# Ranks of the second sparse product by four columns, and sums added one group later

### What does this kernel compute?

```python
src, dst = edge_index
edge_w = dinv[src] * dinv[dst] * (src != dst)
def spmm(h):
    agg = segment_sum(h[src] * edge_w[:, None], dst, num_segments=12500)
    return agg + self_w[:, None] * h
h = spmm(x @ W1 + b1)
h = relu(batch_norm(h))
h = spmm(h @ W2 + b2)             # the second sparse product
x = layernorm(x + h)
# then attention: scores per edge, a softmax over the edges of one source node,
# weighted sums of v[col] by source node
```

### What was edited?

Turned tiles, comparisons, masks and look-ups go by four columns instead of two. The multiply-reduce of each column becomes one product over four columns and one reduce. ScalarE's two copies of a turned group are made in different steps of the loop. The results of a group of four in a sparse product are added to the node tiles during the next group, between VectorE's other operations; this part holds for both products.

```diff
@@ vector_end_step of the first product @@
+            def vector_end_step(self, dve, i, k, add_earlier):
+                if k % 4 == 1:
+                    for m in range(4):
+                        add_earlier(m)
...
@@ class Ranks @@
-            PAIRS, NEXTS = 4, 4
+            QUAD, RINGS, NEXTS = 4, 2, 4
...
-                self.hot_hi, self.hot_lo = tmp("hot_hi", [P, 2, P, HALF], BF16), tmp("hot_lo", [P, 2, P, HALF], BF16)
-                self.earlier = tmp("earlier", [P, 2, 2 * P], BF16)
-                self.lo_t, self.lo_t_bf = tmp("lo_t", [P, self.PAIRS, 2 * P]), tmp("lo_t_bf", [P, self.PAIRS, 2 * P], BF16)
+                self.lows_ready, self.highs_ready, self.turned, self.turns_kept, self.alike_ready, self.earlier_ready, self.counted, self.next_ready, self.found, self.multiplied, self.picked = (
+                    sem(n) for n in ("lows_ready", "highs_ready", "turned", "turns_kept", "alike_ready", "earlier_ready", "counted", "next_ready", "found", "multiplied", "picked"))
+                self.hot_hi, self.hot_lo = tmp("hot_hi", [P, 2, NT, HALF], BF16), tmp("hot_lo", [P, 2, P, HALF], BF16)
+                self.earlier = tmp("earlier", [P, 2, self.QUAD * P], BF16)
+                self.lo_t, self.lo_t_bf = tmp("lo_t", [P, self.RINGS, self.QUAD * P]), tmp("lo_t_bf", [P, 2, self.QUAD * P], BF16)
                 self.next_slot = tmp("next_slot", [P, self.NEXTS, NT])
-                self.junk = tmp("junk", [P, 2, NT])
+                self.products = tmp("products", [P, self.QUAD, NT])
                 self.slot = tmp("slot", [P, 2, HALF])
                 self.turned_bank, self.found_in, self.running, self.alike = bank[0], [bank[1], bank[2]], bank[3], alike_bank
...
             def keep_earlier(self, dve, u, b):
 
                 dve.wait_ge(self.alike_ready, u + 1)
-                need(dve, self.found, 2 * (u - 1))
-                nc.vector.scalar_tensor_tensor(self.earlier[:, b % 2, :], not_before[:, :, :].rearrange("p a b -> p (a b)"), 1.0, self.alike[:, 0:2 * P],
+                need(dve, self.found, (u - 1) * self.QUAD)
+                nc.vector.scalar_tensor_tensor(self.earlier[:, b % 2, :], not_before[:, :, :].rearrange("p a b -> p (a b)"), 1.0, self.alike[:, :],
                                                ALU.add, ALU.mult).then_inc(self.earlier_ready, 1)
...
             def found_at(self, k):
-                return self.found_in[k // 2 % 2][:, k % 2 * NT:(k % 2 + 1) * NT]
-
-            def pick_pair(self, dve, i, k):
-
-                c, h = i * TURN + k, k // HALF
-                dve.wait_ge(self.found, c + 2)
-                need(dve, self.picked, c)
-                for m in (k, k + 1):
-                    last = nc.vector.tensor_tensor_reduce(out=self.junk[:, m % 2, :], in0=self.found_at(m), in1=self.hot(self.hot_hi, m, NT),
-                                                          scale=1.0, scalar=0.0, op0=ALU.mult, op1=ALU.add,
-                                                          accum_out=self.slot[:, h, m % HALF:m % HALF + 1])
-                last.then_inc(self.picked, 2)
-                self.keep_earlier(dve, i * (TURN // 2) + k // 2 + 2, k // 2 + 2)
-
-            def turn_pair(self, pe, u, half, k):
+                at = k % self.QUAD * NT
+                return self.found_in[k // self.QUAD % 2][:, at:at + NT]
+
+            def quad_step(self, dve, i, k, add_earlier):
+
+                quad = i * (TURN // self.QUAD) + k // self.QUAD
+                if k % self.QUAD == 1:
+                    add_earlier(0)
+                    self.keep_earlier(dve, quad + 1, k // self.QUAD + 1)
+                    add_earlier(1)
+                if k % self.QUAD < self.QUAD - 1:
+                    return
+                c, h, at = i * TURN + k, k // HALF, k % HALF - (self.QUAD - 1)
+                add_earlier(2)
+                dve.wait_ge(self.found, c + 1)
+                highs = self.hot_hi[:, h, :, at:at + self.QUAD].rearrange("p n k -> p k n")
+                looked_up = self.found_in[k // self.QUAD % 2][:, 0:self.QUAD * NT].rearrange("p (k n) -> p k n", n=NT)
+                nc.vector.tensor_tensor(self.products[:, :, :], looked_up, highs, ALU.mult).then_inc(self.multiplied, 1)
+                add_earlier(3)
+                dve.wait_ge(self.multiplied, quad + 1)
+                nc.vector.tensor_reduce(self.slot[:, h, at:at + self.QUAD], self.products[:, :, :], AX.X, ALU.add).then_inc(self.picked, self.QUAD)
+
+            def turn_quad(self, pe, u, half, k):
 
                 if k % HALF == 0:
                     pe.wait_ge(self.lows_ready, half + 1)
                 need(pe, self.turns_kept, 2 * u)
-                for m in range(2):
+                for m in range(self.QUAD):
                     last = nc.tensor.matmul(self.turned_bank[:, m * P:(m + 1) * P], self.hot(self.hot_lo, k + m, P), ident_bf[:, :],
                                             start=True, stop=True)
                 last.then_inc(self.turned, 1)
 
-            def compare_pair(self, pe, u, b):
-
-                pe.wait_ge(self.turns_kept, 2 * u + 2)
+            def compare_quad(self, pe, u, b):
+
+                pe.wait_ge(self.turns_kept, 2 * u + 1)
                 need(pe, self.earlier_ready, u)
-                for m in range(2):
-                    one = self.lo_t_bf[:, b % self.PAIRS, m * P:(m + 1) * P]
+                for m in range(self.QUAD):
+                    one = self.lo_t_bf[:, b % 2, m * P:(m + 1) * P]
                     last = nc.tensor.matmul(self.alike[:, m * P:(m + 1) * P], one, one, start=True, stop=True)
                 last.then_inc(self.alike_ready, 1)
...
             def tensor_start(self, pe):
                 nc.tensor.matmul(self.running[:, 0:NT], self.base[:, :], ident[0:NT, 0:NT], start=True, stop=True).then_inc(self.counted, 1)
-                self.turn_pair(pe, 0, 0, 0)
-                self.turn_pair(pe, 1, 0, 2)
-                self.compare_pair(pe, 0, 0)
-                self.turn_pair(pe, 2, 0, 4)
-                self.compare_pair(pe, 1, 1)
+                for u in range(2):
+                    self.turn_quad(pe, u, 0, u * self.QUAD)
+                    self.compare_quad(pe, u, u)
...
-                if k % 2 == 0:
+                if k % self.QUAD == 0:
                     pe.wait_ge(self.earlier_ready, u + 1)
-                if k % 2 == 0:
-                    need(pe, self.picked, c - 2)
-                at = slice(k % 2 * P, (k % 2 + 1) * P)
-                t.matmul(self.found_at(k), self.lo_t[:, k // 2 % self.PAIRS, at], self.next_slot[:, k % self.NEXTS, :], start=True, stop=False)
-                last = t.matmul(self.found_at(k), self.earlier[:, k // 2 % 2, at], high, start=False, stop=True)
+                    pe.wait_ge(self.turns_kept, 2 * u + 2)
+                    need(pe, self.multiplied, u - 1)
+                at = slice(k % self.QUAD * P, (k % self.QUAD + 1) * P)
+                t.matmul(self.found_at(k), self.lo_t[:, k // self.QUAD % self.RINGS, at], self.next_slot[:, k % self.NEXTS, :], start=True, stop=False)
+                last = t.matmul(self.found_at(k), self.earlier[:, k // self.QUAD % 2, at], high, start=False, stop=True)
                 if k % 2 == 1:
                     last.then_inc(self.found, 2)
-                    self.compare_pair(pe, u + 2, k // 2 + 2)
+                if k % self.QUAD == self.QUAD - 1:
+                    self.compare_quad(pe, u + 2, k // self.QUAD + 2)
 
             def tensor_end_step(self, pe, i, k):
-                if k % 2 == 1:
-                    self.turn_pair(pe, i * (TURN // 2) + k // 2 + 3, 2 * i + (k + 5) // HALF, k + 5)
+                if k % self.QUAD == 1:
+                    ahead = k - 1 + 2 * self.QUAD
+                    self.turn_quad(pe, i * (TURN // self.QUAD) + ahead // self.QUAD, 2 * i + ahead // HALF, ahead)
...
-            def keep_turns(self, act, u, b):
+            def keep_turns(self, act, u, b, exact):
 
                 act.wait_ge(self.turned, u + 1)
-                need(act, self.found, 2 * (u + 1 - self.PAIRS))
-                nc.scalar.copy(self.lo_t_bf[:, b % self.PAIRS, :], self.turned_bank[:, 0:2 * P]).then_inc(self.turns_kept, 1)
-                nc.scalar.copy(self.lo_t[:, b % self.PAIRS, :], self.turned_bank[:, 0:2 * P]).then_inc(self.turns_kept, 1)
+                if exact:
+                    need(act, self.found, (u + 1 - self.RINGS) * self.QUAD)
+                    nc.scalar.copy(self.lo_t[:, b % self.RINGS, :], self.turned_bank[:, :]).then_inc(self.turns_kept, 1)
+                else:
+                    need(act, self.alike_ready, u - 1)
+                    nc.scalar.copy(self.lo_t_bf[:, b % 2, :], self.turned_bank[:, :]).then_inc(self.turns_kept, 1)
 
             def scalar_start(self, act):
-                self.keep_turns(act, 0, 0)
-                self.keep_turns(act, 1, 1)
+                self.keep_turns(act, 0, 0, False)
+                self.keep_turns(act, 0, 0, True)
```

(114 more changed lines are left out.)

### What did one profiled run look like?

How to read it: one execution, slowest core, us unless ns; L and a number is a source line. 1 busy time by engine, 2 the same in 40 slices (tenths; PEclk the granted TensorE clock), 3 DMA queues, 4 the chain that set the end, 5 groups by cost and what they waited for, 6 DMA issues and landing times. The chain is left out here.

```text
span 8743.4 us, 194822 instructions
## 1 busy us (share of the span) xinstructions
PE 6310.5 (72%) x37588; PEld 5092.4 (58%) x37589; DVE 5655.5 (65%) x15514; ACT 2621.5 (30%) x9043; POOL 6092.5 (70%) x6650
## 2 busy tenths in 40 slices
PE   6588888888758888888885555655556488836774
PEld 5455556556547777777774344444444377725663
DVE  7544444455448888878875655555555478888887
ACT  7411111111123333333331100000000055527884
POOL 6477777777757777767677577777777677726665
PEclk8788888998878888878886788788888799968997
DMA  1133343344342222212112333333333466625663
GB/s 48 47 107 105 106 107 107 109 109 110 91 126 55 55 55 55 54 51 52 51 51 57 103 114 113 113 113 113 113 114 113 132 167 168 167 58 142 165 164 91
DMA packets 1043673, 868.47 MB, mean 99 GB/s; under 512 B 188168, under 2 KB 936312, under 8 KB 1043624
## 3 DMA queue, kind: packets, MB, share of 16 engines
q0 software_dynamic: 179664, 437.87, 16.4%
q1 hardware_dynamic: 643032, 319.49, 14.0%
q10 hardware_dynamic: 220928, 110.57, 4.3%
HBM read 578.04 MB, written 287.84 MB: 99 GB/s over the span
## 5 line engine op out<-in xcount | busy, mean ns | idle before, releaser
L1568 POOL DMA_INDIRECT spmm_rows<-h_table,spmm_index_ring x3136 | 3134.0, 999 | 1133.2 <-issue 900.2
L1646 PE MATMUL bank<-spmm_rows,spmm_hot 128*128 x6660 | 1644.8, 340 | 650.5 <-SPq L1543 434.7
L1646 PEld LDWEIGHTS bank<-spmm_rows,spmm_hot 128*128 128x128 f32 x6660 | 1284.0, 232 | 1131.3 <-issue 1124.9
L1925 POOL DMA_INDIRECT kv_sorted<-expand_payload,expand_where_ring x1568 | 1504.5, 960 | 498.4 <-issue 419.8
L1620 DVE TENSOR_TENSOR region_ab<-region_ab,bank 128x128 f32 x3330 | 956.7, 287 | 1148.2 <-PE bank L1646 748.7
L1946 PE MATMUL bank<-region_ab,expand_hot_t 128*128 x3336 | 1101.2, 487 | 791.8 <-DVE expand_hot_t L1963 791.1
L1979 DVE SCALAR_TENSOR_TENSOR expand_payload<-expand_payload,region_c,bank 128x256 f32 x1668 | 799.7, 479 | 901.2 <-SPq L1887 626.7
L1946 PEld LDWEIGHTS bank<-region_ab,expand_hot_t 128*128 128x128 f32 x3336 | 779.8, 246 | 968.9 <-issue 842.1
L852 ACT COPY spmm_beside_next_slot<-bank 128x98 f32<-128x98 f32 x1568 | 377.6, 241 | 1316.3 <-PE bank L815 1299.9
L2116 POOL TENSOR_TENSOR score_terms<-score_q_sb,score_k_rows 128x512 f32<-128x512 f32 x420 | 528.8, 1270 | 240.1 <-ACT score_q_sb L2064 204.7
L823 PE MATMUL bank<-spmm_beside_next_slot,spmm_beside_lo_t 128*128 128x98 f32 x3136 | 694.0, 308 | 0.0
(11 more groups left out here) (358 smaller groups left out, 11578.0 us busy)
## 6 DMA issues: line engine op xcount, KB each, us to landing
score_k_rows<-kv_sorted SPq DMA_DIRECT2D x420, 288.0 KB
mix_mixed<-kv_sorted SPq DMA_DIRECT2D x420, 256.0 KB
spmm_beside_attr_sb<-in_edge_attr_dram ACTq DMA_DIRECT2D x390, 256.0 KB
spmm_rows<-h_table,spmm_index_ring POOLq DMA_INDIRECT x3136
kv_sorted<-expand_payload,expand_where_ring POOLq DMA_INDIRECT x1568
kv_sorted<-spmm_beside_blank SPq DMA_DIRECT2D x1, 15232.0 KB
kv_sorted<-spmm_beside_blank SPq DMA_DIRECT2D x98, 136.0 KB
h_table<-region_ab SPq DMA_DIRECT2D x28, 448.0 KB, 3.0
```

Of the source, the lines that this page charges most:

```text
L1568: nc.gpsimd.indirect_dma_start(rows[:, k, :], None, table, bass.IndirectOffsetOnAxis(ap=index_ring[:, h, k % HALF:k % HALF + 1], axis=0)). ...
L1646: last = nc.tensor.matmul(sums_of(k), hot[:, k // HOTS % HOT_GROUPS, k % HOTS, :], tile_of(rows, place[k % HALF]), start=True, stop=True)
L1925: nc.gpsimd.indirect_dma_start(kv_sorted, bass.IndirectOffsetOnAxis(ap=where_ring[:, h, k % HALF:k % HALF + 1], axis=0), payload[:, k, 0:R ...
```

### How fast was the old version?

| what | value |
|---|---|
| time, median of 3 runs | 8746.45 us (8742.36 to 8749.11) |
| span of the profiled execution | 8743.4 us |
| busy: PE / DVE / ACT / POOL | 72% / 65% / 30% / 70% |
| slices 13 to 21 of 40: PE / DVE / POOL, busy tenths | 8 or 9 / 7 or 8 / 7 |

### What happened to the run time?

The edit cost 4.2% of the run time.

| | before | after |
|---|---|---|
| time, median | 8744.41 us | 9113.15 us |
| ratio, 95% interval | | 1.0422 (1.0407 to 1.0438) |
| span of the profiled execution | 8743.4 us | 9124.1 us |
| second sparse product, first to last product with rows | 2189.3 us | 2535.7 us |
| first sparse product, the same | 2031.1 us | 2056.5 us |

The kernel became 4.2% slower, and 346.4 us of the 380.7 us between the two spans lie in the second sparse product. These are the groups by line in the same stretch as in the earlier trace rows, 2700 to 4500 us of the kernel after. The columns are count | busy, mean ns | idle time before them with what ended it.

What follows compares the result with a forecast made beforehand. Two close limits were taken in the second sparse product: GpSimd's gathers and issue (1.24 us a column) and TensorE's passes. Eight columns going from 10.6 to 11.4 us gave +0.8 x 196 = +157 us: 8900 us, range 8700 to 9070.

Steps and rivals of the forecast that it cites:

- The wait: Second sparse product: ScalarE copies 512 columns before the next slots, idling TensorE about 1.0 us per four columns, 2.0 in eight.
- How much of it hides: Second sparse product: loose TensorE time absorbs part of the 2.0 us stall; eight columns need 11.0 to 12.6 us.
- some 1.6 us are loose: TensorE in eight columns, 10.6 us: about 8.0 us of passes and 1.0 us idle before the product's matmul leave this.
- I take 11.4 us: Eight columns of the second sparse product, between 11.0 and 12.6 us, since half-clock stretches have nothing loose; +157 us.
- The clock: TensorE idling more may bring more stretches at half clock; no size given.
- VectorE's relief: Second sparse product: fewer VectorE operations gain some 0.8 us in four columns, and adds stop waiting; alone worth little.
- The other side: Stall falls wholly into loose time, TensorE follows GpSimd at 1.24 us a column, 8610 us; faster by over 0.2%: 0.17.

### Why the prediction had the side and missed the size

The main cause is shown: ScalarE's bf16 copy of a turned group of four stood ahead of its copy of the next slots and waited for a turn that TensorE had just issued, so that TensorE idled 0.84 us in nearly every group (288 times in the 290 groups from 2700 to 4500 us). With that copy moved one column later, and nothing else changed, the kernel took 8696 us instead of 9113 us.

- **The wait: right.** The prediction read from the order of instructions that TensorE would stand about 1.0 us per four columns behind a 0.586 us and a 0.241 us copy. Measured: 241.7 us in 288 waits, 0.84 us each, with the two copies at 0.586 and 0.243 us.
- **How much of it hides: wrong.** The prediction put TensorE's own work in eight columns at about 8.0 us, set 1.0 us of idle time before the product with the gathered rows apart, said of what was left of 10.6 us "some 1.6 us are loose", and let about 1.2 us of the 2.0 us stall fall into it: "I take 11.4 us" (12.39 us were measured), a net +0.8 us and +157 us in all. The loose time was not there. The work took 9.10 us in the kernel before (1541.24 / 1355 x 8), and TensorE idled 1.53 us in all, 0.99 us of it before that product (167.9 / 1355 x 8) and 0.48 us before the comparison, nearly all in waits for the mask. The prediction's own row of 500 us, 430.58 us for 3001 passes, gives 9.2 us for 64, not 8.0. In the kernel after, the wait before the running count is 1.62 us longer and idle time rose by 1.06 us. Of the 0.56 us between them the mask waits' 0.48 us went in the kernel with the later adds alone too, which has no stall. The plain measure is the kernel with the copy moved: without the stall it idles 1.36 us, with it 2.59 us, while the wait itself makes 1.60 us. So 0.37 us of the stall were taken up, by a shorter wait before the product with the gathered rows (1.20 us became 0.76 us), and not 1.2 us.
- **The clock: named, but not in the sum.** The prediction said that more idle time might bring more stretches at half clock and gave it no price. The granted clock of the stretch fell from 0.85 to 0.78, and the same 64 passes took 9.80 us instead of 9.10 us: +0.70 us, 137 us over 196 groups of eight columns, 40% of the loss. The prediction had it at nothing. With six extra products of TensorE, which nothing uses, in each stall the clock was 0.86 and the kernel 54 us faster than without them. The Trainium skill's page "TensorE: Matmul & The Clock Gate", section "What's actually happening", says that the throttled state is the default and that activity releases it. By that rule, the traces agree in the main: the clock is 0.89 where TensorE idles 1.39 us in eight columns (the later adds alone), 0.78 where it idles 2.59 us, 0.62 at 2.91 us (ScalarE's copy made twice) and 0.50 at 4.73 us (the kernel by pairs, with ScalarE waiting for a turn just issued). It does not go by that sum alone: the kernel before has 0.85 at 1.53 us, and the one with extra products 0.86 at 2.11 us.
- **VectorE's relief: wrong in both halves.** The prediction had VectorE gain 0.8 us in four columns from fewer operations, worth little. Its busy time per four columns went from 4.28 us (1450.6 / 1355 x 4) to 4.15 us (1206.6 / 1162 x 4): the product over 392 values takes 0.873 us and its reduce 0.557 us, 1.43 us against four multiply-reduces of 0.322 us. But moving the adds into the next group, alone and in the kernel by pairs, made it faster by 0.7% (8680 us against 8742). In its trace TensorE's wait for the mask falls from 79.2 to 1.0 us in 1800 us, and the adds' waits for each other from 156.5 to 21.8 us. By VectorE's order the mask then no longer stands behind a row of four adds that wait for each other; no run moves the mask alone.
- **The other side: not reached.** The prediction's strongest way to a faster kernel was that TensorE follows GpSimd at 1.24 us a column, 8610 us. Even with the stall removed the stretch runs at 1800 / 1398 = 1.29 us a column, where TensorE still holds GpSimd up for 111.7 of 1800 us.

The sum of the terms as measured: +1.06 us idle and +0.70 us slower passes are 1.76 us in eight columns, 345 us, where the prediction had 0.8 us. The first product added 25 us, for which the prediction had no term. In the four other kernels with the later adds it is 19 to 22 us longer than before, and with the old adds and ScalarE one pair ahead 10 us, so about half of it may be the run's own spread.

Whether groups of four are worth anything once the copy is in its place stays open: with them the kernel took 0.9946 of the time before (0.9929 to 0.9962), by pairs with the later adds alone 0.9930 (0.9911 to 0.9946), and the intervals overlap.

### What carries over to other kernels?

When work for two consumers goes through one engine's fixed order, put the copy that the busiest engine waits for ahead of any copy that waits for something just issued; widening a group moves such a copy against its producer even where every semaphore count is scaled rightly. Take the bounding engine's busy and idle time from the rows of the very stretch before calling any of it loose, expect a new wait to shorten others by a part only (here 0.37 of 1.60 us), and add what the granted clock costs the whole stage when that engine idles more. A chain of small operations that wait for each other can be spread between others, so that nothing that somebody waits for stands behind it.

### What did the runs show of the hardware?

- Short and regular idle times can pull TensorE's clock down. In the kernel by pairs with ScalarE one pair further ahead, waits of 0.97 us, once in each 4.4 us (two of eight columns that take 17.76 us), left it at 0.50 for the whole stretch; waits of 1.34 us once in 7.0 us (groups of four, ScalarE's bf16 copy made twice) gave 0.62, of 0.84 us once in 6.2 us (the changed kernel) 0.78. Six extra products in each group, which nothing uses, raised 0.78 to 0.86 and made the kernel 54 us faster.
- A wait at TensorE can cost more than its length: with ScalarE's bf16 copy made twice, an added wait of 0.50 us in 392 groups, 197 us, cost 340 us. Only 63 us of them are idle time, as another wait grew shorter; 270 us are the same passes at a mean clock of 0.62 instead of 0.78.
- VectorE's product of 392 float values from PSUM with a bf16 tile read in steps of eight elements took 0.873 us, its reduce of 392 contiguous floats 0.557 us. Only the two times are shown, no run separates the step from the PSUM source. The Trainium skill's page "VectorE: DVE Perf Modes", section "⚠️ The TRN2 errata — SBUF-src ops pay a fixed extra latency per instruction", has (N+151)/0.96 ns for an fp32 tensor_tensor add, by which 392 values would take 566 ns, an estimate; the product is 54% above it, and the measurement decides.
